# Routing by sorted tiles instead of all experts on every token, in a two-layer decoder on one core

## The chip, the core and the metric

One core of a Trainium2 chip runs the whole program. The metric is device time in microseconds, the median of three runs.

## The reference, cut to what matters

32 sequences of 256 tokens with 256 features pass two layers: random-feature attention, cross-attention over 120 keys, a gated rotation network (three cycles), a selective scan (512 channels, 16 states), a gated context product, and last a mixture of eight experts. Each step is added to its input and normalised. What the change touches is the last:

```python
    logits = xt @ router_w + router_b
    probs = jax.nn.softmax(logits, axis=-1)
    gate = jnp.max(probs, axis=-1)
    idx = jnp.argmax(probs, axis=-1)
    out_all = jnp.einsum('th,ehd->ted', xt, expert_w) + expert_b[None, :, :]
    e_out = jnp.take_along_axis(out_all, idx[:, None, None], axis=1)[:, 0, :]
    y = gate[:, None] * e_out
```
The output is layernorm(x + y). The reference's own inputs route 558 to 1,519 of the 8,192 tokens to each expert, very unevenly from one group of tokens to the next.

## The kernel before, in words

Work goes in 16 groups of 512 tokens (two sequences, NT = 4 tiles of 128 tokens). A pipeline of three stages runs over them: in one turn, group f does the first layer (attention, cross-attention, rotation), group m the scan, group b the context product and the experts, and the group after f (nxt) its first products. There are two turns without b (f = 0 and 1), 13 full turns in a hardware loop, one without nxt, one with m and b alone, and a last one with b alone. Every engine has its own list of the turn's steps, written out by hand (`turn` L817 on TensorE, `turn_` L1212 on VectorE, L1505 on ScalarE, L1674 on GpSimd; SyncE's loop L506), and semaphores tie them together.

The scan of a turn is 64 steps on VectorE (`step` L1068, the scan itself L1078). ScalarE makes the decay of each (`decays` L1457, up to 12 ahead, RING), and GpSimd adds the states (`add_states` L1657, the add L1667), 15 adds and one product with the gate (L1672) for each of four channel blocks. Scan k writes slot k mod 6 (HRING) of h_ring, so it waits until add k-6 has read it. Behind each block VectorE makes the output (L1084); the fourth of these ends the scan of a turn, and ln3_sum follows it (L1038, L379). Between the scans VectorE does the other groups' work, at places given by `states(m, n)`: the second normalize_context (L1013), ln2_sum, norm_apply of ln2 (L404), rotate (L1023 to L1036, after ScalarE's `cycle`, L1496), values, ln1_sum.

The experts of group b: `router` (L771) and `route` (L1135) give logits and the one-hot `pick`; `weigh_expert` (L1154) the weight 1/sum at the chosen expert and zero at the other seven. TensorE turns the weights (`turn_weights` L779), ScalarE copies them (`copy_weights` L1489), `expert_bias` (L785) makes the bias, and `start_sum` (L1164) adds it to x. Then 16 steps (`experts` L794) multiply each tile by two experts' weights, and `combine` (L1172, the operation L1188) adds each expert's result times its weight into the sum, 32 operations of 128x256 a turn:

```python
                v.scalar_tensor_tensor(out=acc[:, t, :], in0=MB[s % 2][:, e * D:(e + 1) * D],
                                       scalar=weight[:, t, x:x + 1], in1=acc[:, t, :], op0=ALU.mult,
                                       op1=ALU.add).then_inc(expert_added.sem, 1)
```
`ln6_stats` and `ln6_apply` (L1192, L1205) end it, and SyncE stores the group with one DMA (L484). `mamba_out` (L738), the product that follows the scan, uses the same two PSUM banks (MB) and waits for all 32 (L741). A matrix product in the code (`mm`, L533) is two MATMUL records in the profile, and all have the line L534.

## Time and profile before

| | us |
|---|---|
| median of three runs (lowest 3054.77, highest 3076.7) | 3062.41 |
| the profiled execution: its span, first to last instruction | 3035.5 |
| median of the runs less that span | 26.9 |
| one full turn (13 of them in the loop) | some 177.5 |

The span is the profiled execution's own time as far as the profile has it. VectorE's and GpSimd's times are of single instructions; those of a group "x5" run from the first's start to the last's end.

### The profile page before, as it was taken

To read this page: it belongs to the slowest core of one execution; us is meant where nothing else is said; L and a number is where in the kernel's file an instruction comes from. 1 tells how busy PE (TensorE), PEld (TensorE's weight loads), DVE (VectorE), ACT (ScalarE), POOL (GpSimd) and SP (SyncE) were. 2 spreads that over 40 slices of the span, in tenths; PEclk is the share of its full clock that TensorE was granted. 3 is DMA by queue.
4 is the path that set the end of the run, shared out by engine and by line. 5 is a ranking of instruction groups with operands and counts; after the bars stand their busy time and mean duration, and the time that the engine had idled before them with its cause. 6 is when DMAs were issued, how large, how long until landed. Compare 5 with 4: busy or idle time off the path is not lost.

```text
span 3035.5 us, 41554 instructions
## 1 busy us (share of the span) xinstructions
PE 2527.7 (83%) x11020; PEld 1466.1 (48%) x11020; DVE 2426.7 (80%) x4128; ACT 1785.7 (59%) x3174; POOL 1490.0 (49%) x1159
## 2 busy tenths in 40 slices
PE   6986898979889897888989888898988889887556
PEld 3544454544455454444545444554554455444323
DVE  2258888897888889788888988888898888988783
ACT  1557574756657475665747566574756657475620
POOL 1036464654536465454646645454564545456460
PEclk7867899898999889899998989899898989989687
DMA  3000000000000000000000000000000000000000
GB/s 133 11 8 11 14 11 15 14 6 19 10 21 11 15 14 4 21 10 14 17 15 14 4 21 10 15 17 14 14 4 21 10 15 7 7 7 1 14 7 7
DMA packets 16837, 45.63 MB, mean 15 GB/s; under 512 B 2248, under 2 KB 7056, under 8 KB 16400
## 3 DMA queue, kind: packets, MB, share of 16 engines
q1 hardware_dynamic: 16656, 43.96, 4.3%
q14 instruction: 159, 1.30, 0.1%
q8 instruction: 22, 0.36, 0.0%
HBM read 35.57 MB, written 8.39 MB: 14 GB/s over the span
## 4 chain that ended last, share of the span: by engine, by line
PE 52%; DVE 24%; issue 14%; ACT 8%; DVEq 2%; POOL 0%; ACTq 0%; DMA 0%; SPq 0%; POOLq 0%
PE bank L534 50%; DVE h_ring L1078 10%; DVE x L1188 3%; DVE ln_stats L386 2%; DVE smax L990 1%; PE bank L412 1%; ACT L1327 1%; DVE x L404 1%; ACT a_ring L1475 1%; DVE soft L1057 1%; ACT gate L1421 1%; ACT L1481 1%; DVE ln_mv L390 1%; ACT kmask L1350 1%; ACT spare L1411 1%
## 5 line engine op out<-in xcount | busy, mean ns | idle before, releaser
L1667 POOL TENSOR_TENSOR ysum<-ysum,h_ring 128x512 f32<-128x512 f32 x896 | 1156.1, 1290 | 540.5 <-DVE h_ring L1078 476.4
L1078 DVE TENSOR_TENSOR_SCAN h_ring<-a_ring,bank 128x512 f32<-128x512 f32 x1024 | 1172.1, 1200 | 51.5 <-ACT bank L1470 26.4
L1475 ACT ACTIVATE a_ring<-soft,decay 128x510 f32<-128x510 f32 x1024 | 670.8, 716 | 158.7 <-DVE h_ring L1078 158.3
L534 PE MATMUL bank<-w_expert_w,x45T 128*128 128x512 f32 x1024 | 535.3, 669 | 190.5 <-DVE x L1188 184.1
L534 PEld LDWEIGHTS bank<-w_expert_w,x45T 128*128 128x128 f32 x1024 | 210.5, 213 | 479.7 <-DVE x L1188 246.1
L1654 POOL TENSOR_TENSOR soft<-xc,soft 128x512 f32<-128x512 f32 x64 | 81.1, 1278 | 635.5 <-ACT soft L1453 635.5
L534 PE MATMUL bank<-x3T,w_winT 128*128 128x512 f32 x512 | 276.9, 674 | 32.7 <-ACT x3T L418 24.4
L990 DVE TENSOR_REDUCE smax<-bank 128x4 f32<-128x480 f32 x256 | 156.4, 652 | 141.4 <-PE bank L534 141.4
L534 PE MATMUL bank<-qT,kmask 32*120 32x256 f32 x1024 | 216.5, 517 | 50.2 <-ACT spare L1374 41.7
L534 PE MATMUL bank<-spare,w_cn_w 128*128 128x256 f32 x768 | 218.3, 409 | 36.7 <-ACT spare L1407 22.5
L1188 DVE SCALAR_TENSOR_TENSOR x<-bank,weight,x 128x256 f32<-128x256 f32 x512 | 213.7, 474 | 40.1 <-PE bank L534 38.9
L397 ACT ACTIVATE ln_logv<-ln_mv,eps 128x4 f32<-128x4 f32 x96 | 28.4, 296 | 315.3 <-DVE ln_mv L390 231.7
L1667 POOL TENSOR_TENSOR ysum<-h_ring 128x512 f32<-128x512 f32 x64 | 81.4, 1271 | 247.0 <-DVE h_ring L1078 246.7
L1374 ACT ACTIVATE spare<-bank 120x512 f32<-120x512 f32 x256 | 138.5, 593 | 92.6 <-PE bank L534 92.5
L534 PE MATMUL bank<-kmask,qT 32*128 32x240 f32 x1024 | 150.1, 413 | 46.0 <-DVE smax L990 45.2
L534 PEld LDWEIGHTS bank<-spare,w_cn_w 128*128 128x128 f32 x768 | 132.1, 193 | 105.8 <-ACT spare L1407 37.4
L534 PE MATMUL bank<-x12T,w_cn_w 128*128 128x256 f32 x768 | 180.0, 385 | 2.3 <-ACT x12T L1360 2.3
L534 PEld LDWEIGHTS bank<-x3T,w_winT 128*128 128x128 f32 x512 | 100.7, 213 | 153.4 <-issue 103.3
L412 PE MATMUL bank<-w_ident,x 128*128 128x128 f32 x640 | 131.4, 335 | 49.4 <-DVE x L404 45.5
L534 PEld LDWEIGHTS bank<-x12T,w_cn_w 128*128 128x128 f32 x768 | 146.0, 192 | 40.3 <-issue 20.1
L1407 ACT ACTIVATE spare<-bank,w_columns 128x256 f32<-128x256 f32 x192 | 80.4, 471 | 137.3 <-PE bank L534 136.9
L534 PEld LDWEIGHTS bank<-qT,kmask 32*120 32x120 f32 x1024 | 97.7, 231 | 122.4 <-ACT spare L1374 86.2
(146 smaller groups left out, 3877.0 us busy)
## 6 DMA issues: line engine op xcount, KB each, us to landing
x0T<-in_xT SPq DMA_DIRECT2D x16, 512.0 KB, 3.2
x<-in_x SPq DMA_DIRECT2D x16, 512.0 KB, 4.5
out<-x SPq DMA_DIRECT2D x16, 512.0 KB, 3.1
ctxT<-in_ctxT SPq DMA_DIRECT2D x16, 240.0 KB, 2.6
ctxTb<-in_ctxT SPq DMA_DIRECT2D x16, 240.0 KB, 2.6
ctxb<-in_ctx SPq DMA_DIRECT2D x16, 240.0 KB, 3.0
w_expert_w<-in_expert_w SPq DMA_DIRECT2D x1, 2048.0 KB
w_winT<-in_winT SPq DMA_DIRECT2D x1, 1024.0 KB
```

What stands on the lines that cost most here:

```text
L386: n.chain.then(v.bn_stats(n.stats[:, t, :], n.sum[:, t, :]))
L390: last = v.bn_aggr(n.mv[:, t, :], n.stats[:, t, :])
L412: last = pe.transpose(banks[c][:, t * P:(t + 1) * P], n.x[:, t, c * P:(c + 1) * P], ident[:, :])
L534: return pe.matmul(o, l, r, start=start, stop=stop)
L990: v.tensor_reduce(smax[:, t, :].rearrange("p (e r h) -> p r e h", e=DC, r=4)[:, r, :, :], bank[u % 3][:, 0:480].rearrange("p (e h k) -> p ...
L1078: scanned.then(v.tensor_tensor_scan(h_ring[:, k % HRING, :], a_ring[:, k % RING, :, :].rearrange("p b s -> p (b s)"), xc2, 0.0, ALU.mult, ...
L1188: v.scalar_tensor_tensor(out=acc[:, t, :], in0=MB[s % 2][:, e * D:(e + 1) * D], scalar=weight[:, t, x:x + 1], in1=acc[:, t, :], op0=ALU.mu ...
L1374: a.activation(probs[:, s % 4, :, :].rearrange("p k s -> p (k s)"), bank[s % 3][0:KEYS, :], ACT.Exp, scale=1.0 / np.sqrt(DK)).then_inc(pro ...
L1407: a.activation(h1[:, b, r, :], bank[b][:, r * S:(r + 1) * S], ACT.Gelu, bias=col("cn_b1", r)).then_inc(l1_ready.sem, 1)
L1475: a.activation(a_ring[:, k % RING, :, 1:S], delta[:, c, :].rearrange("p (b s) -> p b s", b=NB)[:, :, 1:S], ACT.Exp, scale=decay[:, k:k + 1 ...
L1654: p.tensor_tensor(out=delta[:, c, :], in0=xc[:, c, :], in1=soft[:, c, :], op=ALU.add)\
L1667: p.tensor_tensor(out=total, in0=first, in1=h_ring[:, k % HRING, :], op=ALU.add)\
```

## The change

All tokens get a place in an HBM scratch `sorted_x` with one region of 8,192 rows for each expert. In a turn, group b's router result is counted on TensorE (`count`), `find_places` gives each token its row, and GpSimd scatters the 512 rows (features, gate, token number: 1,040 bytes each) with four indirect DMAs of 128 rows. `plan_turn` picks up to four full tiles (128 tokens of one expert each), out of all groups so far. GpSimd gathers, with eight more, the weights and bias of each tile's expert (128 rows of 3,072 bytes) and the tile's rows. TensorE turns the rows (8 transposes), ScalarE copies them, TensorE does 12 products of 128x256 (two for the weights and one for the bias, for each of the four tiles), VectorE four operations `sorted_add` and the normalisation, and GpSimd stores with four indirect DMAs by token number. Index values beyond the end skip a row. The turn that has b alone only scatters; behind it come five rounds (TAIL = 20 tiles) over two sets of buffers that finish what is left, in tiles that need not be full. All indirect DMAs are issued on GpSimd: after add 20 (scatter), 24 (gather) and 53 (store). With the reference's inputs four full tiles are there in 12 of the 15 turns (1, 3 and 3 in the first three), and 12 tiles are left for the tail, so that its last two rounds move nothing, but issue all their DMAs.

```diff
@@ constants, weights
+REGION = B * S
+ROW = D + 4
+GATE, TOKEN = D, D + 1
+WROW = DC * D + D
+TAIL = 20
+SCATTER_AFTER, GATHER_AFTER, STORE_AFTER = 20, 24, 53
-    "router_w": (P, DC * EXPERTS), "expert_w": (P, DC * EXPERTS * D), "expert_b": (EXPERTS, D),
+    "router_w": (P, DC * EXPERTS),
-        gate = sb("gate", [P, NB, S])
-        couple = sb("couple", [P, NB, S])
+        gate = couple = sb("couple", [P, NB, S])
+        sorted0 = Sorted("sorted0", n6, x45T, sb("sorted_rows", [P, NT, ROW]), sb("sorted_weights", [P, NT, WROW]))
+        sorted1 = Sorted("sorted1", n7, x12T, ring_a[:, 0:NT * ROW].rearrange("p (t d) -> p t d", t=NT),
+                         ring_h[:, 0:NT * WROW].rearrange("p (t d) -> p t d", t=NT))
+        sorted_x = nc.dram_tensor("sorted_x", (EXPERTS * REGION, ROW), I32, kind="Internal").ap()
@@ SyncE: store(g) and its calls are gone
-                sp.dma_start(at(out, g), n6.x[:, :, :]).then_inc(stored.sem, 16)
@@ TensorE
-                    pe.wait_ge(expert_added.sem, expert_added.at(g, 0))
+                    if b is not None:
+                        pe.wait_ge(n6.sum_ready.sem, n6.sum_ready.at(b, 2))
+            def count(g):
+                pe.wait_ge(pick_ready.sem, pick_ready.at(g, 1))
+                mm(MB[1][:, 0:(NT + 1) * EXPERTS], before16[:, :], pick[:, :, :].rearrange("p t e -> p (t e)"),
+                   True, False)
+                for t in range(NT):
+                    last = mm(MB[1][:, (t + 1) * EXPERTS:(NT + 1) * EXPERTS], ones16[:, :],
+                              pick[:, t, :].unsqueeze(1).to_broadcast([P, NT - t, EXPERTS]), False, t == NT - 1)
+            def sorted_turn(k, g, banks):
+                pe.wait_ge(k.rows_ready.sem, k.rows_ready.at(g, k.rows_ready.per))
+                for c in range(DC):
+                    for t in range(NT):
+                        last = pe.transpose(banks[c][:, t * P:(t + 1) * P], k.rows[:, t, c * P:(c + 1) * P],
+                                            ident[:, :])
+            def sorted_experts(k, g, banks):
+                pe.wait_ge(k.weights_ready.sem, k.weights_ready.at(g, k.weights_ready.per))
+                pe.wait_ge(k.xT_ready.sem, k.xT_ready.at(g, DC))
+                for t in range(NT):
+                    out_ = banks[t // 2][:, t % 2 * D:t % 2 * D + D]
+                    for c in range(DC):
+                        mm(out_, k.xT[:, c, t * P:(t + 1) * P], k.weights[:, t, c * D:(c + 1) * D], c == 0, False)
+                    last = mm(out_, ones_rows[:, :], k.weights[:, t, DC * D:WROW], False, True)
@@ TensorE turn(): turn_weights, expert_bias and the six calls of experts are gone
+                        elif k == 13:
+                            count(b)
                     cycle(f, 0)
+                if b is not None and m is not None:
+                    sorted_turn(sorted0, b, MB)
                 if nxt is not None:
                     keys(nxt, f)
                     values(nxt, f)
+                if b is not None and m is not None:
+                    sorted_experts(sorted0, b, MB)
@@ TensorE, behind the last turn
+            sorted_turn(sorted0, G - 1, MB)
+            sorted_turn(sorted1, 0, TURN)
+            for r in range(TAIL // NT):
+                k, q = tail_round(r)
+                if r > 1:
+                    sorted_turn(k, q, TURN if r % 2 else MB)
+                sorted_experts(k, q, TAIL_OUT[r % 2])
@@ VectorE (find_places: 5 operations; plan: 11; sorted_add: 4 and norm_stats)
+                place_chain.link(v.tensor_tensor(out=place[:, :, :], in0=counts, in1=over_tiles(fill[:, :]), op=ALU.add))
+                place_chain.then(v.tensor_tensor(out=fill[:, :], in0=fill[:, :], in1=total, op=ALU.add))
...
+                v.tensor_copy(slot[:, :], start[:, 0:NT]).then_inc(place_ready.sem, 1)
...
+                    last = v.scalar_tensor_tensor(out=k.y[:, t, :], in0=banks[t // 2][:, t % 2 * D:t % 2 * D + D],
+                                                  scalar=k.rows[:, t, GATE:GATE + 1], in1=k.rows[:, t, 0:D],
+                                                  op0=ALU.mult, op1=ALU.add)
@@ VectorE turn_(): start_sum, the eight calls of combine, ln6_stats and ln6_apply are gone
+                states(m, 18)
+                if b is not None:
+                    find_places(b)
+                states(m, 20)
+                if b is not None and m is not None:
+                    plan_turn(b)
                 states(m, 22)
...
+                states(m, 42)
+                if b is not None and m is not None:
+                    sorted_add(sorted0, b, MB)
...
                 states(m, 52)
+                if b is not None and m is not None:
+                    norm_apply(v, n6, b)
...
+                if b is not None and m is not None:
+                    v.wait_ge(scattered.sem, scattered.at(b, scattered.per))
+                    v.wait_ge(sorted0.stored.sem, sorted0.stored.at(b, sorted0.stored.per))
@@ VectorE, behind the last turn
+            plan_tail(G - 1)
+            for r in range(TAIL // NT):
+                k, q = tail_round(r)
+                sorted_add(k, q, TAIL_OUT[r % 2])
+                if r == 1:
+                    norm_apply(v, n6, G - 1)
+                if r:
+                    norm_apply(v, k.n, q)
@@ ScalarE turn_(): copy_weights is gone
                     cycle(f, 0)
+                if b is not None and m is not None:
+                    sorted_copy(sorted0, b, MB)
+                if f is not None:
                     nat()
...
                     cycle(f, NB)
                     nat()
+                if b is not None and m is not None:
+                    norm_rstd(a, n6, b)
@@ GpSimd
+            def scatter(g):
+                p.wait_ge(place_ready.sem, place_ready.at(g, 1))
+                for t in range(NT):
+                    p.indirect_dma_start(out=sorted_x, out_offset=bass.IndirectOffsetOnAxis(slot[:, t:t + 1], 0),
+                                         in_=x45rows[:, t, :].bitcast(I32), in_offset=None,
+            def gather(k, q, g, index_, j0):
+                p.memset(tokens, BIG).then_inc(k.cleared.sem, 1)
+                p.wait_ge(plan_ready.sem, plan_ready.at(g, 1))
+                for j in range(NT):
+                    p.indirect_dma_start(out=k.weights[:, j, :], out_offset=None, in_=ins["expert_w"],
+                p.wait_ge(scattered.sem, scattered.at(g, scattered.per))
+                for j in range(NT):
+                    p.indirect_dma_start(out=k.rows[:, j, :].bitcast(I32), out_offset=None, in_=sorted_x,
+            def store(k, q):
+                for t in range(NT):
+                    p.wait_ge(k.n.x_ready.sem, k.n.x_ready.at(q, t + 1))
+                    p.indirect_dma_start(out=out_rows, in_=k.y[:, t, :], in_offset=None,
                         if k in DELTA_AFTER:
                             deltas(g, DELTA_AFTER[k], DELTA_AFTER[k] + 1)
+                            if k == SCATTER_AFTER:
+                                scatter(b)
+                            elif k == GATHER_AFTER:
+                                gather(sorted0, b, b, index, 0)
+                            elif k == STORE_AFTER:
+                                store(sorted0, b)
@@ GpSimd, behind the last turn
+            scatter(G - 1)
+            gather(sorted0, G - 1, G - 1, tail_index, 0)
+            gather(sorted1, 0, G - 1, tail_index, NT)
+            for r in range(TAIL // NT):
+                k, q = tail_round(r)
+                store(k, q)
+                if r + 2 < TAIL // NT:
+                    p.wait_ge(k.stored.sem, k.stored.at(q, k.stored.per))
+                    gather(k, q + 1, G - 1, tail_index, (r + 2) * NT)
```

## Rows read from the trace of the kernel before

**Rows 1.** The page's busy times: engine, busy us, share of the span, instructions.
```profile
PE 2527.7 (83%) x11020; PEld 1466.1 (48%) x11020; DVE 2426.7 (80%) x4128; ACT 1785.7 (59%) x3174; POOL 1490.0 (49%) x1159
```

**Rows 2.** Busy time by engine in one turn: stretch, length, PE, PEld, DVE, ACT, POOL, clock.
```profile
1804.00:1981.00 177.00, 153.41 (x686) 89.35 (x687) 150.77 (x257) 110.70 (x198) 92.98 (x72) 0.89 0.04 14
```

**Rows 3.** Timeline of VectorE in one turn: start, us, operation, [idle before it, releaser].
```profile
1741.28 0.75 DVE L1084 SCALAR_TENSOR_TENSOR xpad<-ysum,w_columns,xc 128x512 f32<-128x512 f32 x1
...
1811.60 0.92 DVE L1151 TENSOR_TENSOR pick<-prank,rmax 128x32 f32<-128x32 f32 x1
...
1826.68 1.22 DVE L1078 TENSOR_TENSOR_SCAN h_ring<-a_ring,bank 128x512 f32<-128x512 f32 x1 [1.64 <-ACT a_ring L1475]
...
1835.96 1.38 DVE L404 TENSOR_SCALAR x<-x,ln_mv,ln_rstd 128x256 f32<-128x256 f32 x4 [1.88 <-ACT ln_rstd L399]
...
1838.83 5.65 DVE L1078 TENSOR_TENSOR_SCAN h_ring<-a_ring,bank 128x512 f32<-128x512 f32 x5
...
1851.69 1.23 DVE L1031 TENSOR_TENSOR qT<-couple,x12T 128x256 f32<-128x256 f32 x1 [2.31 <-ACT couple L1426]
...
1898.78 12.33 DVE L1078 TENSOR_TENSOR_SCAN h_ring<-a_ring,bank 128x512 f32<-128x512 f32 x11
1911.02 1.64 DVE L1188 SCALAR_TENSOR_TENSOR x<-bank,weight,x 128x256 f32<-128x256 f32 x4
...
1918.77 0.75 DVE L1084 SCALAR_TENSOR_TENSOR xpad<-ysum,w_columns,xc 128x512 f32<-128x512 f32 x1
1920.42 1.29 DVE L379 TENSOR_TENSOR spare<-bank,x 128x512 f32<-128x512 f32 x2 [0.90 <-PE bank L718]
```

**Rows 4.** Timeline of GpSimd in the same turn.
```profile
1774.67 2.36 POOL L1648 TENSOR_TENSOR x<-x,w_rows 128x1024 f32<-128x1024 f32 x1
1776.98 2.04 POOL L1640 TENSOR_TENSOR feats<-x0T 128x512 f32<-128x512 f32 x2
...
1840.21 6.68 POOL L1667 TENSOR_TENSOR ysum<-ysum,h_ring 128x512 f32<-128x512 f32 x5 [4.68 <-DVE h_ring L1078]
...
1900.16 14.74 POOL L1667 TENSOR_TENSOR ysum<-ysum,h_ring 128x512 f32<-128x512 f32 x11 [0.17 <-DVE h_ring L1078]
1914.98 1.33 POOL L1672 TENSOR_TENSOR ysum<-ysum,res 128x512 f32<-128x512 f32 x1
```

**Rows 5.** Timeline of TensorE in the same turn; two records are one product.
```profile
1825.25 3.62 PE L534 MATMUL bank<-w_wo,qT 128*128 128x256 f32 x16
1828.80 1.99 PE L534 MATMUL bank<-w_expert_b,ug 8*128 8x256 f32 x8
...
1888.16 3.60 PE L534 MATMUL bank<-w_expert_w,x45T 128*128 128x512 f32 x8
1896.76 5.80 PE L534 MATMUL bank<-w_expert_w,x45T 128*128 128x512 f32 x8 [5.00 <-DVE x L1188]
```

**Rows 6.** Costliest groups: operation, count | busy us, mean ns | idle before, releaser.
```profile
L534 PE MATMUL bank<-w_expert_w,x45T 128*128 128x512 f32 x1024 | 535.3, 669 | 190.5 <-DVE x L1188 184.1
...
L1188 DVE SCALAR_TENSOR_TENSOR x<-bank,weight,x 128x256 f32<-128x256 f32 x512 | 213.7, 474 | 40.1 <-PE bank L534 38.9
```

**Rows 7.** The SyncE queue's issue, and the page's time to landing of the same store.
```profile
1750.17 0.36 SPq L484 DMA_DIRECT2D out<-x  x1
...
out<-x SPq DMA_DIRECT2D x16, 512.0 KB, 3.1
```

**Rows 8.** Timeline of the start and of the last two turns, all engines.
```profile
1.41 0.91 DVE L942 MEMSET vals<- 120x1024 f32 x1 [0.16 <-issue]
...
2931.62 17.16 POOL L1667 TENSOR_TENSOR ysum<-ysum,h_ring 128x512 f32<-128x512 f32 x12 [0.54 <-DVE h_ring L1078]
...
2980.92 0.19 DVE L1150 TENSOR_REDUCE rmax<-prank 128x4 f32<-128x32 f32 x1
2981.14 0.19 DVE L1151 TENSOR_TENSOR pick<-prank,rmax 128x32 f32<-128x32 f32 x1
...
3032.43 0.34 SPq L484 DMA_DIRECT2D out<-x  x1
```

More of the change, by code:

```diff
@@ L78 @@
 N_ROWS = sum(n for _, n in ROWS.values())
+E1 = EXPERTS + 1
+PLACES = {}
+for _name, _n in [("fill", EXPERTS), ("done", E1), ("expert", E1), ("full", NT), ("some", TAIL), ("turn", TAIL),
+                  ("row", TAIL), ("wrow", TAIL), ("token", NT)]:
+    PLACES[_name] = (sum(n for _, n in PLACES.values()), _n)
+N_PLACES = sum(n for _, n in PLACES.values())
 WEIGHTS = {
@@ L514, in _ @@
                 load_keys((i, 4))
-                store((i, 0))
             x_free(G - 2)
@@ L1192, in ln6_stats @@
-            def ln6_stats(g):
-                n = n6
-                n.chain.start(v, g)
-                v.wait_ge(expert_added.sem, expert_added.at(g, 2 * MOE))
-                for t in range(NT):
-                    n.chain.then(v.bn_stats(n.stats[:, t, :], acc[:, t, :]))
-                n.chain.settle()
-                v.sem_inc(held.sem, 1)
-                for t in range(NT):
-                    last = v.bn_aggr(n.mv[:, t, :], n.stats[:, t, :])
-                last.then_inc(n.var_ready.sem, 1)
-                n.chain.end()
@@ L1205, in ln6_apply @@
-            def ln6_apply(g):
-                n = n6
-                v.wait_ge(n.rstd_ready.sem, n.rstd_ready.at(g, 1))
-                for t in range(NT):
-                    v.tensor_scalar(n.x[:, t, :], acc[:, t, :], n.mv[:, t, 0:1], n.rstd[:, t:t + 1],
-                                    ALU.subtract, ALU.mult).then_inc(n.x_ready.sem, 1)
+                gate_chain.start(v, g)
+                gate_chain.link(v.tensor_reduce(psm[:, :], prob[:, :, :], AX, ALU.add))
+                gate_chain.then(v.reciprocal(x45rows[:, :, GATE], psm[:, :]))
@@ new lines, in own_rows, with plan_turn @@
+            def own_rows(n):
+                at = PLACES["row"][0]
+                return W["places"][:, at:at + 2 * TAIL].rearrange("p (k j) -> p k j", k=2)[:, :, 0:n]
+            def plan_turn(g):
+                begin = plan(g, NT, 2, places("full"), enough[:, :], passed[:, :], chosen[:, :], steered[:, :],
+                             start[:, :])
+                v.tensor_tensor(out=index[:, :, :], in0=begin, in1=own_rows(NT), op=ALU.add)\
+                    .then_inc(plan_ready.sem, 1)
@@ L1732, in host_arrays, with over_lanes @@
     head_rows = np.tile(head_rows, (4, 1, 1))
+    before = np.triu(np.ones((P, P), np.float32), 1).astype(mybir.dt.np(BF16))
+    experts = np.zeros((EXPERTS, P, WROW), np.float32)
+    experts[:, :, 0:DC * D] = w["L1_ffn_expert_w"].reshape(EXPERTS, DC, P, D).transpose(0, 2, 1, 3).reshape(EXPERTS, P, -1)
+    experts[:, 0, DC * D:] = w["L1_ffn_expert_b"]
+    experts = experts.reshape(EXPERTS * P, WROW)
+    lane, step = np.arange(P)[:, None], np.arange(TAIL)[None, :]
+    region = np.arange(EXPERTS)[None, :] * REGION
+    def over_lanes(a):
+        return np.broadcast_to(np.asarray(a, np.float32).reshape(1, -1), (P, np.asarray(a).size))
+    places = {
+        "fill": over_lanes(region), "done": over_lanes(np.append(region, BIG)),
+        "expert": over_lanes(np.arange(E1) * P), "full": over_lanes(P * np.arange(1, NT + 1)),
+        "some": over_lanes(P * np.arange(TAIL) + 1), "turn": over_lanes(step),
+        "row": (lane + P * step).astype(np.float32), "wrow": (lane + 0 * step).astype(np.float32),
+        "token": (NT * lane + np.arange(NT)[None, :] - T).astype(np.float32),
+    }
     arrays = {
```

350 lines of the change are left out of this document (206 added, 144 removed).

## Prediction

> **What bounds the kernel now.** I read the page's busy times first, then the busy times turn by turn, the timelines of one turn engine by engine, and the timeline of the end. TensorE is busy for 83% and VectorE for 80% of the span [rows 1], and within one turn of 177 us they have 153 and 151 us, GpSimd 93 [rows 2]. Such averages name no bound, so I go through the turn from one fourth L1084 (1741.28) to the next (1918.77): 177.5 us [rows 3]. Its first half (to 1838) is a chain over TensorE, ScalarE and VectorE: VectorE waits 1.88 us for the ln2 rstd before it may go on. In the second half VectorE hardly idles: two waits for the rotation's coupling (2.31 and 1.43 us, the first in the rows), and one long burst of scans, eleven in 12.33 us, 1.12 each [rows 3]. GpSimd idles there (4.68 us before 1840.21), but it is slower when it works: eleven adds in 14.74 us, 1.34 each, and its last product ends at 1916.31, only 2.5 us before VectorE's end of the turn [rows 4]. The reader should see both at once: VectorE sets the second half, with GpSimd close behind it, and every added microsecond on GpSimd has to fit into gaps that the scans leave, since VectorE can run no more than six scans ahead.
>
> **What goes.** TensorE loses the expert products, 535.3 us in all, 33.5 a turn [rows 6], and the bias, 1.99 [rows 5]. Much of it went on beside VectorE's scans. VectorE loses 32 additions, 213.7 us in all [rows 6]; at 1.64 for four [rows 3] that is 13.1 a turn, and 1.3 for start_sum.
>
> **What comes, on TensorE and VectorE.** Twelve products of 256 columns are 24 records at 3.62/16 = 0.23, 5.4 us [rows 5]; eight transposes are at most 1.8 at that price. TensorE's balance is some 28 us less. VectorE gets four operations like L1188 (1.64) and 17 small ones for places and plan. The end of the run shows such operations at 0.19, started 0.22 apart [rows 8]: 3.7 us. Its balance is 14.4 - 1.6 - 3.7 = 9 us less a turn.
>
> The same `pick` took 0.92 in a full turn, beside GpSimd's adds, and 0.19 in the last turn, without them [rows 3, 8]. So operations that read two SBUF tiles can be held by GpSimd. Of the 17 about nine do; if one in three is held for the 0.73 difference, that is 2 us. Bounds: none held, 0; all, 6.6. I take 2. The Trainium skill, SBUF — State Buffer, section Who interferes with whom, says that a VectorE instruction with two SBUF inputs blocks against a GpSimd instruction that reads SBUF, for the whole instruction. By that rule the trace agrees for `pick` (0.92 against 0.19).
>
> The plan's 3.7 lie before the second normalize_context and move ln2's products by about 1.5, since two waits there take up some (one is the 1.64 behind ScalarE, which was held by copy_weights, now gone [rows 3]). Against that, the bias product (1.99) in front of the second random-feature product is gone [rows 5], so ln2's rstd comes 0.4 earlier; with the 2 us of holding, 1.6 later. ln3_sum loses its wait of 0.90 [rows 3], because mamba_out need not wait for the last addition any more. The first four additions stood in front of scan 24: 1.6 less. Scan 24 ended at 1839.95 (1838.83 + 1.12); it now ends at 1839.95 - 0.9 - 1.6 + 1.6 = 1839.1.
>
> **What comes, on GpSimd: 16 indirect DMAs a turn.** No row shows one. From below stands SyncE's issue of a DMA of 128 rows, 0.36 [rows 7]; from above GpSimd's longest instruction, 2.36. GpSimd's one-tile product takes 2.04 for two, 1.02 each [rows 4]. I take that and 0.08 between: t = 1.1 us on GpSimd for each, because GpSimd must itself read 128 indices and write 128 addresses, and the plain row of SyncE is not its work. The Trainium skill (SBUF — State Buffer, section A bandwidth-pool intuition that's wrong (but worth ruling out)) gives about 620 ns for a DMA issued from GpSimd alone; at 0.62 my sum would come to about 3,052 in place of 3,147, by the slopes below. No row here shows it.
>
> *Scatter*, 4t = 4.4, falls into GpSimd's waits around scans 22 and 23 and is hidden up to about t = 1.8. *Gather*: add 24 ends at 1839.1 + 1.3 = 1840.4, then 0.3 and 8t = 8.8: 1849.5. Behind it stand adds 25 and on. VectorE has scan 30 done by 1845.8 and must wait for add 25 (1850.9); it then does scan 31, two rotations, three scans, values, scans 35 and 36, output, three scans. The rows arrive near 1852.5, TensorE turns them, and it, ScalarE's copies and behind these the keys' mask and decays 36 and on are still in time. The new operations and statistics (3.4) come at 1866, two scans, and the rotation that waits for ScalarE's second cycle, which has moved with all of it: about 1875. Eight scans, ln6's and ln1's work (4.4), and scan 50 ends at 1893.1. The last adds are then GpSimd's own bound: adds 50 to 53, 5.4; *store*, 4t + 0.2 = 4.6, with nothing to hide it; ten adds, 13.4; the product, 1.33: 1917.8, against 1918.77 for the output before. The turn gains 0.9, where VectorE had 9 less to do.
>
> TensorE now stands idle for long pieces of the second half. Eight records took 5.80 behind 5.00 idle and 3.60 without it [rows 5]. I charge half of these 2.2, 1.1, on the path at the turn's start; bounds 0, and 5 if the products there all run at the lower level. A full turn: -0.9 + 1.1 = +0.2. It occurs 14 times: +3.
>
> In the turn with m and b alone VectorE has nothing but scans behind scan 24, and GpSimd is the bound already: twelve adds 17.16, 1.43 each [rows 8]. Gather, store, and a scatter that is no longer hidden add 13t + 0.5 = 14.8, and its idle time and the earlier start give back about 4: +11. With adds at 1.34 its 37 remaining ones would take 3 less: +8.
>
> **The tail.** From `pick` of the last group (2981.3) the old run needed 54.2 us to the end: 3035.5 [rows 8]. Now, counted from `pick`: count and places 2; plan_tail clears 3,072 and 1,040 columns, at 0.91 for 1,024 [rows 8] 3.7, and has 17 operations of up to 540 columns, 5: the plan is there at 11. Two gathers back to back (TensorE's list puts the turning of round 1 in front of the products of round 0): 29.2, landed 31.7. Turning 2.3, products of both rounds 7.9 + 5.4, additions, statistics, rstd, apply: store 0 at 50.5. From here rounds share GpSimd: store 4.4, landing 3.1 [rows 7], gather 9.1, so store 1 starts at 67, gather 3 ends at 83.5, store 2 at 84.7, gather 4 ends at 101, its rows have landed at 103.7, and with 15.2 for products and norm store 4 starts at 119 and has landed at 126. That is 126 - 54 = +72.
>
> The last turn's mamba_out has three of its four blocks done early: -2. The start clears the new buffers (3.7), beside TensorE's work: +1. SyncE's 16 stores (0.36 each) were never waited for: 0.
>
> **Sum**, on the profiled execution's span: 3035.5 + 3 + 11 + 72 - 2 + 1 = 3120.5. The median of the runs lies 26.9 above the span, so 3147.4; I say 3147, 2.8% slower. Slopes: per us of t the 14 turns cost 14 x 12 = 168 (the scatter is hidden), the turn after them 16, the tail 56: 240 in all. Below t = 0.8 the gather ends before the coupling is ready and only the store's 4 a turn are left, 56.
>
> **Rivals.** (1) *The issue is cheap and the tail is all that is left.* If a DMA costs GpSimd nearly what it costs SyncE (0.43), a turn changes by 0.2 - 3.6 - 1.5 = -4.9, 14 times -69; the next turn 0; the tail 72 - 38 = +34; with -1 for the rest 3026. For it: SyncE's 0.36. Against: every GpSimd instruction of 128 partitions with tile-sized work is over 1 us. This is the other side: gain and tail cancel at t = 0.7, and below it the change is faster. Were also no operation held and no clock lost, it would be 43 less. (2) *The gains pay for the tail.* At t = 0.8: 14 x -3.4 = -48, +6, +55, -1: 3074, no difference. For it: GpSimd's idle times [rows 4]; against: the burst of 14.74 that leaves no room for the store. (3) *GpSimd is the bound throughout.* At the 2.36 of its longest instruction the sum is 240 x 1.26 = 302 more, 3449; at 1.5, 3243. For it: indices have to be read from 128 partitions; against: no arithmetic is done on rows. (4) *The clock.* If TensorE starts each turn at the lower of its two levels (1.2 GHz), 5 us a turn in place of 1.1: +55, 3202. For it: 5.80 against 3.60 [rows 5]; against: the rotation's third cycle and mamba_out still run shortly before the turn ends.
>
> **How the numbers follow.** Chances: my forecast with t from 0.95 to 1.25 (3111 to 3183) 0.42; rival 1, 0.18; rival 2, 0.20; rivals 3 and 4 together 0.20. About 1% (31 us) is what a measurement of this kernel tells from no change. Rival 1 is faster by more, 0.18; rival 2 within it, 0.20; forecast, 3 and 4 slower, 0.62. The range takes in rivals 1 and 2 and of 3 up to t = 1.6 or so with the clock's part: 3025 to 3280; the forecast's own is 3111 to 3183.
>
> **What would show it.** Spacing of indirect DMAs on GpSimd near 1.1 (each step of 0.1 is 24 us). Full turns near 177.7 us. VectorE waiting for the add (L1667's successor) some 5 us after scan 30, and in the burst behind scan 59. `plan` operations of which some take 0.9. TensorE busy near 125 us a turn. From the last `pick` to the end 126 us. The forecast is wrong if turns fall below 174 us (issue cheap, or GpSimd's path not the end of the turn) or if the tail stays under 100.

## The result, and the profile after

The changed kernel takes 3271.1 us (3264.8 to 3277.5), the kernel before 3058.6 beside it: 1.068 times as long, 95% interval 1.064 to 1.072. I had forecast 3147. The direction was right; the loss is 212 us where I had 85. (Medians of four runs each; the kernel before at 3050.3 to 3076.7.)

The profiled execution has a span of 3275.7, against 3035.5. I split both spans at the fourth output of each turn (the last operation of the scan), and put my own terms beside them:

| | before | after | difference | forecast |
|---|---|---|---|---|
| up to the first of these outputs | 320.6 | 322.3 | +1.7 | +1 |
| 14 full turns | 14 x 177.5 | 14 x 187.8 | +144.4 | +3 |
| the turn with m and b alone | 145.2 | 158.1 | +12.9 | +11 |
| the rest | 85.3 | 166.5 | +81.2 | +70 |
| span | 3035.5 | 3275.7 | +240.2 | +85 |

So nine tenths of the miss are in the full turns: 10.1 us in each. One caution on this table: the profiled execution of the kernel before was a quick one. A run's time lies 1.8 above its span, so at its median the kernel before would have a span of 3056.8, 21 more than 3035.5, and up to 1.5 more in each full turn. My sum added 26.9 from the span to the median; the changed kernel's median lies 4.6 *below* its profiled span. That is why the spans miss by 155 us and the medians by 124.

The page's busy times, and the busy times of one turn (columns as in [rows 1, 2]):

```profile
PE 2267.8 (69%) x10524; PEld 1447.8 (44%) x10524; DVE 2526.1 (77%) x4007; ACT 1802.4 (55%) x3206; POOL 1802.2 (55%) x1483
```
```profile
1828.00:2016.00 188.00, 137.38 (x650) 88.12 (x651) 157.91 (x246) 111.82 (x199) 109.75 (x90) 0.80 0.08 27
```

TensorE lost 16 us a turn. VectorE, which lost 32 additions, is busy for 7 us *more*, with 11 operations fewer. Its timeline of one turn, from the output at 1828.66 to the next, shows why (before: [rows 3]):

```profile
1828.66 0.74 DVE L1165 SCALAR_TENSOR_TENSOR xpad<-ysum,w_columns,xc 128x512 f32<-128x512 f32 x1
...
1927.03 7.88 DVE L1159 TENSOR_TENSOR_SCAN h_ring<-a_ring,bank 128x512 f32<-128x512 f32 x7
1941.49 1.22 DVE L1159 TENSOR_TENSOR_SCAN h_ring<-a_ring,bank 128x512 f32<-128x512 f32 x1 [6.58 <-POOL ysum L1835]
1942.63 0.40 DVE L1112 TENSOR_TENSOR qT<-couple,x12T 128x256 f32<-128x256 f32 x1
1942.94 1.49 DVE L1113 TENSOR_TENSOR qT<-couple,x12T 128x256 f32<-128x256 f32 x1
1944.47 1.38 DVE L1114 TENSOR_TENSOR x12T<-x12T,qT 128x256 f32<-128x256 f32 x1
...
1982.00 2.90 DVE L477 TENSOR_SCALAR x<-x,ln_mv,ln_rstd 128x256 f32<-128x256 f32 x4
...
2001.46 5.25 DVE L1159 TENSOR_TENSOR_SCAN h_ring<-a_ring,bank 128x512 f32<-128x512 f32 x4 [1.27 <-POOL ysum L1835]
...
2015.70 0.74 DVE L1165 SCALAR_TENSOR_TENSOR xpad<-ysum,w_columns,xc 128x512 f32<-128x512 f32 x1
```

And GpSimd in the same turn (before: [rows 4]):

```profile
1929.87 1.06 POOL L1802 DMA_INDIRECT sorted_weights<-in_expert_w,index  x1
1931.23 1.01 POOL L1802 DMA_INDIRECT sorted_weights<-in_expert_w,index  x1 [0.30 <-issue]
...
1939.06 1.00 POOL L1810 DMA_INDIRECT sorted_rows<-sorted_x,index  x1 [0.30 <-issue]
1940.08 9.72 POOL L1835 TENSOR_TENSOR ysum<-ysum,h_ring 128x512 f32<-128x512 f32 x7
...
1989.24 4.28 POOL L1835 TENSOR_TENSOR ysum<-ysum,h_ring 128x512 f32<-128x512 f32 x3 [5.13 <-DVE h_ring L1159]
...
2000.03 13.73 POOL L1835 TENSOR_TENSOR ysum<-ysum,h_ring 128x512 f32<-128x512 f32 x10
2013.84 1.32 POOL L1847 TENSOR_TENSOR ysum<-ysum,res 128x512 f32<-128x512 f32 x1
```

Two things are to be seen. An indirect DMA is a record of 1.00 and starts 1.30 after the one before. And behind the eight gathers GpSimd does seven adds at one go, beside which the eight operations of the first rotation pair take 9.1 us (1942.63 to 1951.76) where before they took 3.8 from 1851.69 on [rows 3], all but the first 0.42 each. The last pair (from 2006.63), beside the adds piled up by the stores, again takes 9.1, where it took 4.3.

### The profile page after: what moved, and what is told of

Read it like the earlier page. It is cut to its first block and busy times, and to the rows that moved or that the text cites. A ratio compares the mean times of both kernels' runs of the same rounds, so it can differ in the third digit from the quotient of the medians.

```text
span 3275.7 us, 40753 instructions
## 1 busy us (share of the span) xinstructions
PE 2267.8 (69%) x10524; PEld 1447.8 (44%) x10524; DVE 2526.1 (77%) x4007; ACT 1802.4 (55%) x3206; POOL 1802.2 (55%) x1483
## 3 DMA queue, kind: packets, MB, share of 16 engines
q14 instruction: 160, 1.31, 0.1%
## 5 line engine op out<-in xcount | busy, mean ns | idle before, releaser
L600 PE MATMUL bank<-spare,w_cn_w 128*128 128x256 f32 x768 | 271.9, 505 | 356.5 <-ACT spare L1526 349.3
L600 PEld LDWEIGHTS bank<-spare,w_cn_w 128*128 128x128 f32 x768 | 172.1, 248 | 443.8 <-ACT spare L1526 362.4
L600 PE MATMUL bank<-x12T,w_cn_w 128*128 128x256 f32 x768 | 210.9, 431 | 35.7 <-DVE x12T L1115 20.2
L600 PEld LDWEIGHTS bank<-x12T,w_cn_w 128*128 128x128 f32 x768 | 161.7, 216 | 71.7 <-DVE x12T L1115 25.8
L600 PE MATMUL bank<-w_woutT,xpad 128*128 128x256 f32 x512 | 141.6, 438 | 33.6 <-DVE xpad L1165 33.6
L600 PEld LDWEIGHTS bank<-kmask,qT 32*128 32x128 f32 x1024 | 95.3, 199 | 129.6 <-DVE smax L1071 83.8
L600 PEld LDWEIGHTS bank<-w_woutT,xpad 128*128 128x128 f32 x512 | 113.9, 227 | 60.8 <-DVE xpad L1165 34.7
L600 PE MATMUL bank<-w_wo,qT 128*128 128x256 f32 x256 | 88.2, 520 | 73.4 <-DVE qT L1094 73.4
L1138 DVE SCALAR_TENSOR_TENSOR soft<-xpad,w_columns,soft 128x512 f32<-128x512 f32 x192 | 129.9, 747 | 0.0
```

The costliest lines, as they stand in the source:

```text
L600: return pe.matmul(o, l, r, start=start, stop=stop)
L1138: step = v.scalar_tensor_tensor(out=o, in0=x, scalar=w, in1=o, op0=ALU.mult, op1=ALU.add)
```

## The experiments

All times of a turn below are means over the 14 full turns, taken as above; 177.5 is the kernel before, 187.8 the changed one. Each is from one profiled execution. Four executions of the changed kernel differ by 13 us, 0.9 a turn, and the kernel before by more (3050.3 to 3076.7), so a difference of a microsecond or two a turn between single executions is not firm by itself. Where a run was timed four times its median and ratio stand beside it.

**Without indirect DMAs.**
```diff
-                for j in range(NT):
-                    p.indirect_dma_start(out=k.weights[:, j, :], ...).then_inc(k.weights_ready.sem, 16)
+                p.sem_inc(k.weights_ready.sem, 16 * NT)
...
```


> The changed kernel with all of GpSimd's indirect DMAs left out (scatter, gathers, stores; their semaphores are raised by GpSimd instead, so neither sorted rows nor the output are written); every wait, product, rotation and plan operation stays. Theory (the 16 indirect DMAs and the adds that they pile up are what a full turn gained over my forecast): with them gone the mean full turn falls from 187.8 to 169 to 173 us (the 177.5 of before, less some 9 of removed work on VectorE, plus 1 to 3 for TensorE's lower clock), and six of the eight operations of the first rotation pair fall back from 1.4 to 0.42 us. Rival (TensorE's lower clock or the new small operations make the turn longer): the turn stays above 180 us.

A turn takes 177.5: 10.3 less, and what it took in the profiled execution before the change (up to 179.0 at the median). Both the theory (169 to 173) and the rival (above 180) missed. The DMAs, with the adds that they pile up, do cost 10.3 us a turn. But VectorE's and TensorE's removed work, less what was added, brings nothing, or at most 1.5, where I had 9 us. The timeline of VectorE shows where it ends:

```profile
1864.37 0.42 DVE L1112 TENSOR_TENSOR qT<-couple,x12T 128x256 f32<-128x256 f32 x1 [4.95 <-ACT couple L1545]
...
1870.19 3.44 DVE L1159 TENSOR_TENSOR_SCAN h_ring<-a_ring,bank 128x512 f32<-128x512 f32 x3 [2.80 <-ACT bank L1589]
...
1923.00 1.44 DVE L1112 TENSOR_TENSOR qT<-couple,x12T 128x256 f32<-128x256 f32 x1
1924.37 1.48 DVE L1113 TENSOR_TENSOR qT<-couple,x12T 128x256 f32<-128x256 f32 x1
1925.88 1.37 DVE L1114 TENSOR_TENSOR x12T<-x12T,qT 128x256 f32<-128x256 f32 x1
1927.17 1.48 DVE L1115 TENSOR_TENSOR x12T<-x12T,qT 128x256 f32<-128x256 f32 x1
```

The waits for the coupling and for ScalarE behind it have grown from 2.31 and 1.05 to 4.95 and 2.80, and the last rotation pair is held (7.1 in place of 4.3) although no DMA is there. The first pair runs free, as expected: 3.0.

**Indirect DMAs in the kernel before.**
```diff
+                        if b is not None and k == 20:
+                            extra(b, 0, 4)
+                        if b is not None and k == 24:
+                            extra(b, 4, 8)
+                        if b is not None and k == 53:
+                            extra(b, 12, 4)
```


> The kernel before, with 16 indirect DMAs of 128 rows of 64 bytes added on GpSimd in each full turn (4 behind add 20, 8 behind add 24, 4 behind add 53, into a tile that nobody reads); TensorE's and VectorE's old work is untouched. Theory (GpSimd's time, and VectorE's rotations held beside the piled-up adds): the full turn goes from 177.5 to 192 to 198 us: a wait of some 6 for add 25, 5 for each of two rotation pairs, 1 to 4 for the store's place. If only the DMAs' own time counts and nothing is held, 183 to 189. Rival (the added turn time of the changed kernel came from TensorE's clock and the new work): under 183 us. Spacing of the DMAs: 1.30 us if it is a price of an indirect DMA of 128 rows whatever its bytes; well under 1 us if it goes by the 1 to 3 KB of a row in the changed kernel.

191.4 a turn, +13.9: just below the theory's 192, above the next case's 189. The first rotation pair takes 9.2, the last 6.6. Sixteen DMAs a turn cost more here, 13.9, than in the changed kernel, 10.3; no run says why. Their spacing is 1.30 with 64 bytes a row:

```profile
1767.20 1.00 POOL L1664 DMA_INDIRECT extra_rows<-in_router_w,extra_index  x1 [0.30 <-issue]
1768.50 1.00 POOL L1664 DMA_INDIRECT extra_rows<-in_router_w,extra_index  x1 [0.30 <-issue]
```

**GpSimd waits while VectorE rotates.**
```diff
+                        if k == 25 and b is not None and f is not None:
+                            p.wait_ge(z_ready.sem, z_ready.at(f, 4))
```


> The changed kernel; GpSimd waits after add 25 until VectorE has done the first rotation pair. Theory (the rotations are held by GpSimd's adds, and VectorE, not GpSimd, sets the second half): the eight operations of the first pair take 3.7 us in place of 9.1, GpSimd makes up its pause in the 15 us that it idles later, and a full turn falls by 3 to 5 us from 187.8, the run by 45 to 70 us, to some 3205 to 3225. Rival (GpSimd's chain of adds is the bound from the gather to the output): what VectorE gains GpSimd loses, and the run stays within 15 us of 3271 or gets longer.

184.5 a turn, -3.2; 3230.5 us, 1.057 (1.054 to 1.061). The run gained 41, just short of my 45. The pair runs free at 3.0 in place of 9.1; of these 6 us about half is kept, and GpSimd's pause comes back in part, as in the wait of 1.21 for its product:

```profile
1914.39 0.40 DVE L1112 TENSOR_TENSOR qT<-couple,x12T 128x256 f32<-128x256 f32 x1
1914.71 0.42 DVE L1113 TENSOR_TENSOR qT<-couple,x12T 128x256 f32<-128x256 f32 x1
1915.16 0.42 DVE L1114 TENSOR_TENSOR x12T<-x12T,qT 128x256 f32<-128x256 f32 x1
...
1927.04 1.73 DVE L1165 SCALAR_TENSOR_TENSOR xpad<-ysum,w_columns,xc 128x512 f32<-128x512 f32 x1 [1.21 <-POOL ysum L1849]
```

**Stores at the turn's end.**
```diff
-                            elif k == STORE_AFTER:
-                                store(sorted0, b)
...
                     if b is not None:
+                        store(sorted0, b)
                         p.wait_ge(sorted0.stored.sem, sorted0.stored.at(b, sorted0.stored.per))
+                        p.sem_inc(freed.sem, 1)
```


> The changed kernel with the four stores of a turn moved from behind add 53 to the end of GpSimd's turn, where it idles for 29 us; VectorE waits for them only ahead of the next turn's sorted additions. Theory (VectorE sets the turn's end, held beside the adds that pile up behind the store): its wait of 1.27 us goes, and the last rotation pair falls from 9.1 to about the 7.0 that it takes without indirect DMAs: 3.4 us a turn, mean full turn from 187.8 to 184.4, the run by 45 to 50 us to about 3223. Rival (GpSimd's own chain sets the end, as my prediction had it): the whole 5.2 us of the four DMAs, 182.6 a turn, about 3198. A third outcome, no gain (under 15 us), would say that the turn's end is set elsewhere.

183.8 a turn, -4.0; 3215.5 us, 1.054 (1.049 to 1.059). The last pair takes 7.1. The theory's 3.4 fits better than the rival's 5.2, with 0.6 over; by the medians it is 56 us, where the theory had 45 to 50 and the rival 73.

**ln1's statistics as cover.** As above, and:
```diff
-                if nxt is not None:
-                    ln1_sum(nxt)
                 states(m, len(PLAN) - 1)
+                if nxt is not None:
+                    ln1_sum(nxt)
```


> The kernel with the late stores, and one further edit: VectorE's additions and statistics for ln1 of the next group (3.1 us, which read PSUM) move from ahead of the last eleven scans to behind them, in front of the last rotation pair. It asks whether the work removed from that place (four additions and ln6's statistics, 3.5 us) had been the cover under which GpSimd finished its adds. Theory (it was): the last pair falls from 7.1 to the 4.3 us of before, and the mean full turn from 183.8 to 181 to 182. Rival (the pair is held in any case, or the moved work only delays it): 183.5 or more.

179.5: 4.3 less, more than I had expected. The last pair takes 4.8. The removed `combine` (which reads PSUM) and ln6's statistics had stood there and let GpSimd finish; the change took this cover away. The statistics read SBUF, one input each, and are not held: in the kernel before, four take 1.41 beside GpSimd's burst of adds, and the aggregates behind them 0.38:

```profile
1912.69 1.41 DVE L1197 BATCH_NORM_STATS2 ln_stats<-x 128x6 f32<-128x256 f32 x4
1914.24 0.38 DVE L1201 BATCH_NORM_AGGREGATE ln_mv<-ln_stats 128x2 f32<-128x6 f32 x4
1914.54 0.65 DVE L1031 TENSOR_TENSOR qT<-couple,x12T 128x256 f32<-128x256 f32 x1
```

**A kernel of its own for the holding.** It computes nothing of the reference.

> A kernel of its own: VectorE runs the same five groups of operations (two SBUF inputs of 256 columns; one SBUF input; PSUM and SBUF; scan over SBUF and PSUM of 512; two SBUF inputs of 32 columns) beside an idle GpSimd, beside 40 GpSimd additions of 512 columns, beside 32 indirect DMAs of 128 rows, and beside 40 GpSimd operations with one input. Then indirect DMAs of 128, 64, 32 and 16 rows of 1 KB, and of 128 rows of 4 KB. Theory: beside the additions only the operations with two SBUF inputs are held, each to the end of an addition (0.42 becomes 1.3 to 1.5 at 256 columns, and also at 32 columns up to 1.3), the others are not; beside indirect DMAs nothing is held. Rival: everything that reads SBUF is held, or indirect DMAs hold too. Spacing of indirect DMAs at 128 rows: 1.30 us at 1 KB and at 4 KB a row; if the price goes by the number of rows, 64 rows take about 0.7 to 0.8; if it is a fixed price of the instruction, 1.2 to 1.3.

VectorE's groups beside an idle GpSimd, then beside its additions:

```profile
7.54 2.77 DVE L49 TENSOR_TENSOR o_two<-a,b 128x256 f32<-128x256 f32 x8 [0.16 <-POOLq L66]
10.23 1.70 DVE L51 TENSOR_SCALAR o_one<-a 128x256 f32<-128x256 f32 x8
11.85 2.74 DVE L53 TENSOR_TENSOR o_psum<-bank,b 128x256 f32<-128x256 f32 x8
14.50 4.54 DVE L56 TENSOR_TENSOR_SCAN o_scan<-a,bank 128x512 f32<-128x512 f32 x4
18.96 0.88 DVE L58 TENSOR_TENSOR o_small<-a,b 128x32 f32<-128x32 f32 x8
20.00 10.23 DVE L49 TENSOR_TENSOR o_two<-a,b 128x256 f32<-128x256 f32 x8 [0.15 <-POOLq L68]
20.11 50.65 POOL L72 TENSOR_TENSOR g_out<-b,c 128x512 f32<-128x512 f32 x40 [19.68 <-DVE o_small L58]
30.15 10.21 DVE L51 TENSOR_SCALAR o_one<-a 128x256 f32<-128x256 f32 x8
40.28 2.73 DVE L53 TENSOR_TENSOR o_psum<-bank,b 128x256 f32<-128x256 f32 x8
42.93 4.54 DVE L56 TENSOR_TENSOR_SCAN o_scan<-a,bank 128x512 f32<-128x512 f32 x4
47.39 8.78 DVE L58 TENSOR_TENSOR o_small<-a,b 128x32 f32<-128x32 f32 x8
...
73.37 2.82 POOL L77 DMA_INDIRECT narrow<-in_narrow,idx  x1 [0.30 <-issue]
73.59 1.70 DVE L51 TENSOR_SCALAR o_one<-a 128x256 f32<-128x256 f32 x8
```

Held are the operations with two SBUF inputs, at both sizes (0.35 and 0.11 each become 1.28 and 1.10, one for each GpSimd addition of 1.27), and also the tensor_scalar with one (0.21 becomes 1.28), which my theory had left free. Where one input is in PSUM nothing is held. GpSimd loses nothing that can be seen: its 40 additions take 1.27 each. Beside indirect DMAs VectorE is not held, but one DMA takes 2.82 beside the eight tensor_scalar, and in the next phase another takes 2.32. The DMAs start 1.31 apart at 128 rows of 1 KB and 1.31 at 4 KB; 1.26 at 64 rows, 1.21 at 32, 1.18 at 16: nearly all of it a fixed price of the instruction. The phase with GpSimd's one-input operations says nothing: the DMAs were still queued, and VectorE was done before it began.

The Trainium skill, SBUF — State Buffer, section SBUF: two separate sides, says that an operation of VectorE in a two-port mode, or with two SBUF inputs against a GpSimd operation that reads SBUF, and a GpSimd operation lock each other out: the one that starts first has the ports for its whole instruction. By that rule the run agrees for the operations with two SBUF inputs (0.35 to 1.28). For the tensor_scalar (0.21 to 1.28) it agrees if that ran in a two-port mode, which no run here shows; of VectorE locking out GpSimd's additions the run shows nothing (1.27 throughout).

**What the removed work was worth.** In the kernel before, first the additions alone are left out, then the expert products too:
```diff
-                            v.scalar_tensor_tensor(out=acc[:, t, :], ...).then_inc(expert_added.sem, 1)
+                            v.sem_inc(expert_added.sem, 1)
```


> The kernel before without its 32 expert additions a turn on VectorE (semaphores raised instead; the expert part is missing from the output); TensorE's expert products stay. It asks what the removed VectorE work of 13.1 us a turn was worth. Theory (up to the first rotation pair the turn is a chain over TensorE, ScalarE and VectorE, so only additions behind it count: six groups of 1.64, less what the scans then wait for ScalarE): the full turn falls from 177.5 to 168 to 173 us. Rival 1 (VectorE is the bound throughout): 164 to 166. Rival 2 (it is worth next to nothing, as the changed kernel without indirect DMAs, at 177.5, could suggest): 175 and more.

171.7 a turn: 5.7 less for 13.1 us of VectorE's work, as the theory had it. In this run too the last rotation pair, its cover thinner by four additions, takes 5.6 in place of 4.3.

> As the run without the additions, and TensorE's 32 expert products of a turn are left out too. It asks whether a TensorE with less to do makes the turn longer, by its lower granted clock. Theory: the mean granted clock falls from 0.87 to some 0.80, and the turn comes out 1 to 4 us longer than with the products (additions absent in both). Rival (the products stood in the way of the rest of TensorE's work, and the clock costs nothing on the path): the same or shorter.

169.1, another 2.6 *less*: the theory fell. TensorE's granted clock went from 0.91 to 0.84 over the 14 turns, and the turn became shorter. So a lower mean clock does not by itself make a turn longer. Together the removed work is worth 8.4; since the changed kernel without DMAs is back at 177.5, what the change adds on TensorE, ScalarE and VectorE costs about 8.4 as well (1.5 less, if the kernel before is taken at its median). Three runs, all on the kernel without indirect DMAs, take it apart.

**Without the plan** (`plan` replaced by raising its semaphores):

> The changed kernel without indirect DMAs and without the plan's twelve VectorE operations (4.4 us a turn; the choice of tiles is left out, the places stay). Theory (the plan lies on the way to the coupling, which is a chain): scan 24, the coupling and the output all come 3 to 4.4 us earlier, the full turn at 173 to 174.5 in place of 177.5. Rival (the waits there take it up, as my prediction had it for more than half of the small operations): at most 2 us, 175.5 or more.

171.5: 6.0 less, more than the theory's 3 to 4.4 and than the 4.3 that the operations run. The rest I put down to TensorE. First its product behind normalize_context in the run with the plan, then in this one ([rows 5] has it at 3.62):

```profile
1838.74 5.41 PE L600 MATMUL bank<-w_wo,qT 128*128 128x256 f32 x16 [3.89 <-DVE qT L1094]
```
```profile
1950.64 3.64 PE L600 MATMUL bank<-w_wo,qT 128*128 128x256 f32 x16
```

With the plan TensorE idles for 3.89 in front of it, and it runs 1.8 longer. The windows of the two stretches (columns as in [rows 2]) have the granted clock at 0.69 in the one and 1.00 in the other, so part of it ran at the lower level, 1.2 GHz. It is so in most turns: the product takes 5.63 on average over the 14 with the plan and 4.01 without. 4.3 + 1.6 is close to the 6.0:

```profile
1838.70:1844.20 5.50, 5.46 (x17) 4.51 (x18) 2.93 (x4) 0.00 (x0) 3.03 (x3) 0.69 0.00 0
```
```profile
1950.60:1954.30 3.70, 3.70 (x18) 3.29 (x18) 2.73 (x3) 1.91 (x3) 3.46 (x4) 1.00 0.00 0
```

**The cover, without indirect DMAs** (`ln1_sum` moved as above):

> The changed kernel without indirect DMAs, and ln1's additions and statistics moved behind the last scans, in front of the last rotation pair. Theory (lost cover): the pair falls from 7.1 to about 4.3 to 4.8 us and the full turn from 177.5 to 174.5 to 175.5. With the late stores the same edit gave 4.3 us; if part of that came from the backlog of adds, less comes here. Rival (the pair is on no path without the DMAs): 177 or more.

176.0: 1.5 less, short of the 2 to 3 expected and between theory and rival; by itself it is hardly clear of the spread. The pair did fall, from 7.1 to 4.8, with the cover. Why the same edit brought 4.3 beside late stores is not shown; the adds that pile up behind the gathers are my guess.

**ln6's apply at the turn's end:**

> The changed kernel without indirect DMAs, and ln6's apply moved from beside the adds (2.90 us) to the end of the turn, where GpSimd idles (1.38 us, and partly in a wait for TensorE). Theory: 1.5 to 2.9 us off the full turn of 177.5. Rival (it falls into another wait): under 0.5.

175.4: 2.1 less, as expected. These three, 9.6, are more than the 8.4 and don't add up exactly, each being from one execution; the sorted additions (3.4 us on VectorE) are in none of them.

**A shorter tail.**
```diff
-TAIL = 20
+TAIL = 12
```


> The changed kernel with 12 tiles (three rounds) in the tail in place of 20 (five rounds): the last 8 hold no rows with these inputs. Theory (from store 0 on, each round costs what GpSimd needs for store, landing and gather, 4 x 1.30 + 3 + 8 x 1.30 = 18.6 us): 36 to 40 us less, about 3234. Rival (the products, norm and apply of each round set the tail): under 25 us less.

3234.3 us, 1.058 (1.053 to 1.062): 37 less, 18.4 a round, near the 18.6 of the theory. GpSimd's cycle of store, landing and gather sets the tail.

**Gathers and stores in GpSimd's idle time.** The tiles planned in one turn are multiplied and stored in the next:
```diff
                     if b is not None:
+                        gather_weights(sorted0, b, index, 0)
+                        if s is not None:
+                            store_all(sorted0, s)
+                        gather_rows(sorted0, b, b, index, 0)
```


> The changed kernel with all of a turn's gathers and stores in GpSimd's idle time at the turn's end: the rows gathered by the plan of one turn are turned, multiplied, added and stored in the next. The scatter stays behind add 20. Every operation is still there; only the place of 12 of the 16 indirect DMAs changes. Theory (an indirect DMA costs nothing but GpSimd's time, so it is free where GpSimd idles): the full turn is that of the run without indirect DMAs, 177 to 179 us, in place of 187.8. Rival (the DMAs disturb other engines, through memory or GpSimd's work at the turn's start, or the idle time is too short for 19 us of them): 181 or more. The turn with m and b alone falls from 158 to about 143; the tail, which gets one more set of tiles to finish, grows by 0 to 8 from 166.5. Span about 3120 to 3135.

179.2 a turn, a little above the 177 to 179 of the theory and below the rival's 181; the turn with m and b 145.9 (143 expected), span 3137.5 (3120 to 3135). With all sixteen DMAs the turn is 1.7 above that without any, so the twelve moved ones cost next to nothing there. The tail came out at 158.3, shorter, not longer; no run says why.

**And VectorE's three steps moved**: the plan in front of the first rotation, ln6's apply to the turn's end, ln1_sum behind the last scans.

> As deferred, and three of VectorE's steps moved: the plan from behind scan 20 to the wait of 5 us for the first coupling; ln6's apply from beside the adds to the end of the turn; ln1's additions and statistics behind the last scans. Theory (small operations on the way to the coupling, held operations and lost cover made up for what the removed additions saved): 3 us for the plan, 1.5 for the apply, 2.8 for the last pair, so a full turn of 170 to 173 us, and the run at 3035 to 3070, level with the kernel before. Rival (the coupling's chain runs over TensorE and ScalarE alone and the rest is covered): 176 or more, the run over 3110.

170.2 a turn, 9.0 less than deferred; 3012.9 us, 0.988 (0.984 to 0.991) of the kernel before, better than my 3035. The plan fills the wait for the coupling: it takes 5.7 us there, more than in its old place, and the rotation follows without a wait:

```profile
1950.87 8.99 DVE L1159 TENSOR_TENSOR_SCAN h_ring<-a_ring,bank 128x512 f32<-128x512 f32 x8
1959.77 0.49 DVE L1270 TENSOR_TENSOR full<-fill,done 128x8 f32<-128x8 f32 x1
...
1965.35 0.17 DVE L1302 TENSOR_TENSOR index<-start,w_places 128x8 uint32<-128x8 f32 x1 [0.23 <-DVE start L1288]
1965.48 0.42 DVE L1112 TENSOR_TENSOR qT<-couple,x12T 128x256 f32<-128x256 f32 x1
```

> As deferred_moved, with 12 tiles in the tail in place of 20 (the last 8 hold no rows with these inputs). Theory: another 37 us less, 3000 to 3030, 1 to 2% faster than the kernel before. Rival (the added set of tiles already fills the time that two rounds took): 15 us less or fewer.

2972.6 us, 0.975 (0.972 to 0.979): another 40. Twelve tiles are enough for these inputs, not for all.

## Why the prediction was right or wrong

*A full turn, 177.7 forecast, 187.8 measured.* By my own slopes (12 us per us of t down to 0.8, 4 below) my turn without DMAs would have been 170.9. It measured 177.5: **6.6 of the 10.1 lie in the balance of the other engines** (5.1, if the kernel before is taken at its median). The step that failed is "its balance is 14.4 - 1.6 - 3.7 = 9 us less a turn", and how I carried it along the timeline. Removed work counts only where VectorE is the bound: 5.7 of its 13.1. The plan's operations I took to move ln2's products by 1.5, the waits taking up the rest; they cost 6.0, by VectorE's own 4.3 and, as I read it, by TensorE's idling in front of w_wo. ln6's apply I moved beside the adds at its old price; it takes 2.90 there in place of 1.38, and moving it away gave 2.1. And I took the additions out in front of the last pair without seeing what they covered.

*t = 1.1* was 1.30, 0.2 too low: 2.4 by my slope. My term for what GpSimd does in an indirect DMA (reading 128 indices) was the wrong reason too: 16 rows still cost 1.18. The 0.62 that I had beside it was further off. At 1.30 the DMAs should cost 9.2 a turn; they cost 10.3, so **1.1 is left for the rest**, no more than single executions differ by.

*The holding.* I had the mechanism for nine small plan operations, at 2 us, and not for the 24 operations of the rotations, though [rows 3] has one of them at 1.23. I left them at what they took before, while my own timeline put them beside GpSimd's piled-up adds. Freeing the first pair alone gave 3.2 a turn. Part of it is inside the 6.6, part in the DMAs' price; one mechanism, missed at the first pair, the last pair and ln6's apply.

*Where the adds are the bound.* "The last adds are then GpSimd's own bound" was half right: GpSimd's product and VectorE's last rotation end together (2015.16 and 2015.8), but between the gather and the store GpSimd idles 15 us. VectorE, held by GpSimd, set the second half.

*The events.* The wait behind scan 30 (5 forecast, 6.58) and the one in the last burst (1.27) are there; scan 24 ended at +99.5 (97.8), the gather at +111.4 (108.2), the second pair began at +139.2 (133.7). TensorE is busy for 137 us, not 125: my balance of 28 less came out as 16.

*The clock* I placed at the turn's start, 1.1. The granted clock of the turn fell from 0.89 to 0.80, but in the kernel before fewer products at a lower clock made a shorter turn. What it costs shows where an added wait on another engine leaves TensorE idle: 1.6 on average behind the plan (1.8 in the turn shown), and that this lies on the path is my reading.

*The turn with m and b alone* (+11, measured +12.9; my own slope of 16 would have made it 14 at t = 1.30, so the closeness is partly luck) and *the start* held. *The tail*, 126 from the last pick, was 136.8. The first store began after 51.0 (50.5), the last 71.6 later (68.5): t's 0.2, some 10 us for the 52 DMAs up to there, was more than half made good, in part by products and norm, which from the end of a gather to the store took 18.7 and 16.9 us (first and last) where I had 21.3 and 18. The other 7 come behind the last store:

```profile
3138.87 0.19 DVE L1233 TENSOR_TENSOR pick<-prank,rmax 128x32 bf16<-128x32 f32 x1
...
3189.88 1.03 POOL L1820 DMA_INDIRECT out<-x,sorted_rows  x1 [18.72 <-DVE x L477]
...
3261.50 0.97 POOL L1820 DMA_INDIRECT out<-x,sorted_rows  x1 [11.75 <-DVE x L477]
...
3265.33 0.97 POOL L1820 DMA_INDIRECT out<-x,sorted_rows  x1 [0.30 <-issue]
```

The last DMA is issued at 3266.3 and has landed at 3267.4; the span ends at 3275.7. In the 8 us between, the profile shows no work. The kernel before ends 0.4 after its last landing.

*The rivals.* The cheap issue and the level case were out with t. Rival 3 named the right engine but not the mechanism: at 1.30 GpSimd is not the bound throughout, since 12 of the 16 DMAs became nearly free by moving them. Rival 4 had the loss in TensorE's clock at each turn's start, 5 us; the runs put it in VectorE's work and in the holding, with some 1.6 of the clock behind the plan.

**What stays open:** how the 8.4 of the added work divide exactly, since the three edits overlap; whether a GpSimd operation with one input holds VectorE too; why sixteen DMAs cost more in the kernel before; and what the last 8 us of the tail are.

## What to carry to other kernels

Work taken off an engine is worth what it had on the path, less what it covered: look at which operation stands next to which on the *other* engine once it is gone. When an edit makes GpSimd dense anywhere, price VectorE's operations with two SBUF inputs, and its tensor_scalar, at the length of GpSimd's instruction beside them (1.3 us here); those with an input in PSUM, and the statistics, kept their own. An indirect DMA of 128 rows cost GpSimd 1.3 us at 64 bytes a row and at 4 KB; put it where that engine idles, even a pipeline turn later, before you count what it saves.

## What the runs showed of the hardware that I had not expected

An indirect DMA on GpSimd costs 1.30 us at 128 rows, at 64 bytes and at 4 KB a row, and still 1.18 at 16 rows (of 1 KB). A tensor_scalar with one SBUF input of 256 columns goes from 0.21 to 1.28 beside GpSimd additions, a 32-column operation from 0.11 to 1.10, while the additions keep their 1.27; four statistics operations keep their 1.41. Two indirect DMAs took 2.82 and 2.32 beside eight tensor_scalar operations each. And a kernel became 2.6 us a turn shorter as its mean TensorE clock fell from 0.91 to 0.84.
